# Decoder layer on one core: parts of the batch loop in another order, and masked reductions for units of four heads

## The diff under test

`masked_by_reduction` now holds for every unit from the fourth batch on (`WIDE` is 3): for the units of four heads TensorE's mask product is left out and VectorE makes four masked reductions of 128 columns in place of one reduction of 4 x 128. Parts that were one call (products of cross-attention, statistics, normalisations, the splitting of the maxima, routing choices and places, deviations) become several calls with a further argument, and `step` of all five engines lists them in another order. `begin` and `finish` call the smaller parts mostly in the old order; `statistics1(6, 0)` is called at the end of VectorE's `begin`, and `cross_den(B - 3, ...)` at the start of GpSimd's `finish`. Shown are the mask, one of the split parts, and `step` of TensorE, VectorE and GpSimd; SyncE's and ScalarE's are changed in the same way.

```diff
         def masked_by_reduction(b, kind):
-            return b >= WIDE and kind > 0
+            return b >= WIDE
             ...
-            def cross_scores(k, u):
+            def cross_scores(k, u, z):
                 if not live(k):
                     return
                 t, hf = UNITS[u]
-                if u == 0:
-                    pe.wait_ge(s["q2_lo_done"], k + 1)
-                    if k == 0:
-                        pe.wait_ge(s["alpha_max"], 12 * WIDE)
-                        pe.wait_ge(s["p_exp"], 12 * (WIDE - 1))
-                after(pe, "xexp_done", 4 * k + u)
-                if u < 2:
-                    pe.wait_ge(s["info_lo_done"], 2 * k + u + 1)
-                if u == 1:
-                    pe.wait_ge(s["info_hi_done"], 3 * k + 3)
+                if z == 0:
+                    if u == 0:
+                        pe.wait_ge(s["q2_lo_done"], k + 1)
+                        if k == 0:
+                            pe.wait_ge(s["alpha_max"], 12 * WIDE)
+                            pe.wait_ge(s["p_exp"], 12 * (WIDE - 1))
+                    after(pe, "xexp_done", 4 * k + u)
+                    if u < 2:
+                        pe.wait_ge(s["info_lo_done"], 2 * k + u + 1)
+                    if u == 1:
+                        pe.wait_ge(s["info_hi_done"], 3 * k + 3)
                 q = slice(t * P, (t + 1) * P)
-                pieces = ((0, 512), (512, H0)) if hf == 0 else ((H0, H0 + 512),)
-                for c, (m0, m1) in enumerate(pieces):
+                if z == 0 or hf == 0:
+                    m0, m1 = ((0, 512), (512, H0))[z] if hf == 0 else (H0, H0 + 512)
                     for n, (a, b) in enumerate(((q2_hi, info_hi), (q2_hi, info_lo), (q2_lo, info_hi))):
-                        mm = pe.matmul(ps[:, c, 0:m1 - m0], lhsT=a[:, q], rhs=b[:, m0:m1], start=(n == 0), stop=(n == 2))
-                if hf == 1:
+                        mm = pe.matmul(ps[:, z, 0:m1 - m0], lhsT=a[:, q], rhs=b[:, m0:m1], start=(n == 0), stop=(n == 2))
+                else:
                     mm = pe.matmul(ps[:, 1, 0:TAIL], lhsT=q2[:, q], rhs=info_tail[:], start=True, stop=True)
-                mm.then_inc(s["xs_ps"], 1)
+                if z == 1:
+                    mm.then_inc(s["xs_ps"], 1)
             ...
             def step(i):
                 f, g, j, k, l = i + 1, i - 1, i - 2, i - 3, i - 4
-                cross_values(l, 3)
+                cross_values(l, 3, 0)
+                cross_values(l, 3, 1)
                 out_T(j, 0)
+                scores(i, 0)
                 cross_transposes(k, 0, 0)
-                scores(i, 0)
-                cross_scores(k, 1)
                 out_T(j, 1)
+                cross_scores(k, 1, 0)
+                cross_scores(k, 1, 1)
                 scores(i, 1)
                 cross_transposes(k, 0, 1)
                 value_heads(i)
-                cross_values(k, 0)
+                cross_values(k, 0, 0)
+                cross_values(k, 0, 1)
                 scores(i, 2)
                 value_sums(i)
                 cross_transposes(k, 1, 0)
                 scores(i, 3)
                 norms_T(i)
-                cross_scores(k, 2)
+                cross_scores(k, 2, 0)
+                cross_scores(k, 2, 1)
                 on_T(i)
                 scores(i, 4)
+                values(g, 0)
+                out_proj(j)
                 cross_transposes(k, 1, 1)
-                out_proj(j)
                 scores(i, 5)
                 query_key(i)
-                values(g, 0)
                 scores(i, 6)
+                values(g, 1)
                 gate_logits(i)
                 cross_transposes(k, 2, 0)
                 scores(i, 7)
-                values(g, 1)
+                cross_scores(k, 3, 0)
+                cross_scores(k, 3, 1)
                 scores(i, 8)
-                cross_scores(k, 3)
+                xn2_T(i)
+                cross_values(k, 1, 0)
+                cross_transposes(k, 2, 1)
                 scores(i, 9)
-                cross_values(k, 1)
-                xn2_T(i)
+                cross_query(j)
+                cross_values(k, 1, 1)
+                cross_values(k, 2, 0)
                 scores(i, 10)
-                cross_transposes(k, 2, 1)
-                cross_query(j)
-                cross_values(k, 2)
+                cross_values(k, 2, 1)
                 cross_transposes(k, 3, 0)
+                cross_scores(j, 0, 0)
                 scores(i, 11)
+                cross_transposes(k, 3, 1)
                 ranks(i)
-                cross_scores(j, 0)
+                cross_scores(j, 0, 1)
                 values(g, 2)
                 values(g, 3)
                 maxima_T(i)
-                cross_transposes(k, 3, 1)
             ...
             def step(i):
                 f, g, j, k, l = i + 1, i - 1, i - 2, i - 3, i - 4
+                heads_out(g, 0)
                 alpha_max(i, 7)
                 gate_shift(l)
-                heads_out(g, 0)
                 alpha_max(i, 8)
                 cross_max(k, 3)
+                choices(l, 0)
+                cross_min(k)
                 alpha_max(i, 9)
-                cross_min(k)
-                choices(l)
+                choices(l, 1)
+                query_low(j)
+                choices(l, 2)
                 alpha_max(i, 10)
-                query_low(j)
+                choices(l, 3)
+                choices(l, 4)
+                choices(l, 5)
                 alpha_max(i, 11)
-                negative_maxima(i)
-                places(l)
+                places(l, 0)
+                negative_maxima(i, 0)
+                places(l, 1)
+                negative_maxima(i, 1)
+                places(l, 2)
+                negative_maxima(i, 2)
+                negative_maxima(i, 3)
+                statistics1(f + 2, 1)
+                negative_maxima(i, 4)
                 cross_rec(k)
                 cross_max(j, 0)
                 heads_out(g, 1)
-                cross_add(k)
+                places(l, 3)
+                cross_add(k, 0)
                 head_sums(g, 0)
+                cross_add(k, 1)
                 alpha_max(f, 0)
-                statistics3(k)
+                statistics3(k, 0)
                 head_sums(g, 1)
+                statistics3(k, 1)
                 cross_max(j, 1)
-                head_rec(g)
                 alpha_max(f, 1)
                 value_heads(f)
+                if i < B - 1:
+                    statistics1(i + 4, 0)
+                choices(l, 6)
                 alpha_max(f, 2)
+                choices(l, 7)
+                head_rec(g)
+                choices(l, 8)
+                places(l, 4)
                 alpha_max(f, 3)
                 cross_max(j, 2)
                 alpha_max(f, 4)
                 self_add(g)
+                statistics2(g, 0)
                 alpha_max(f, 5)
-                statistics2(g)
+                statistics2(g, 1)
                 alpha_max(f, 6)
-                statistics1(f + 2)
             ...
@@ -2276,46 +2458,65 @@
                 f, g, j, k, l = i + 1, i - 1, i - 2, i - 3, i - 4
                 masked(g, 8)
                 masked(g, 9)
+                if i > STEPS[0]:
+                    cross_den(k, 0)
                 masked(g, 10)
                 masked(g, 11)
+                weights_lo(f)
+                if i > STEPS[0]:
+                    cross_den(k, 1)
+                residual(g)
                 cross_weight(k)
                 row_inputs(l)
                 info_low(j, 1)
+                deviation1(f + 2, 0)
+                deviation1(f + 2, 1)
+                masked_sums(i, 0)
+                masked_sums(i, 1)
                 masked(i, 0)
-                masked_sums(i)
-                deviation3(k)
+                deviation3(k, 0)
+                deviation3(k, 1)
+                deviation3(k, 2)
+                deviation1(f + 2, 2)
+                masked(i, 1)
+                masked(i, 2)
                 normal_heads(g)
-                masked(i, 1)
-                residual(g)
-                weights_lo(f)
-                masked(i, 2)
                 send_rows(l)
                 masked(i, 3)
                 masked(i, 4)
                 masked(i, 5)
-                deviation2(g)
+                deviation2(g, 0)
+                deviation2(g, 1)
+                deviation2(g, 2)
                 split_rest(f + 1, 0)
+                split_rest(f + 1, 1)
                 info_low(g, 0)
-                split_rest(f + 1, 1)
-                deviation1(f + 2)
                 masked(i, 6)
+                cross_diff(j)
                 masked(i, 7)
-                cross_diff(j)
-                cross_den(j)
```

More of the change, by code:

```diff
@@ L1280, in finish @@
                 cross_query(B - 1)
[L1281 to L1284, removed]
+                cross_values(B - 2, 2, 0)
+                cross_values(B - 2, 2, 1)
+                cross_scores(B - 1, 0, 0)
```

(201 more changed lines are left out.)

424 lines of the change are left out of this document (244 added, 180 removed).

## The program it belongs to

```python
x = x + attn(layernorm(x))          # 16 heads of 8
#   att = (q @ k.T) / sqrt(8); att = softmax(att * tril(ones, k=-1)); out = att @ v; out @ Wr + br
#   the mask multiplies: a masked score is 0 and still takes part in the softmax
x = x + xattn(layernorm(x), ctx)    # ctx: 16 x 1601 x 128
#   q = x @ W.T + b; softmax(q @ ctx.T) @ ctx
x = x + moe(layernorm(x))           # 8 experts, the best 2 of each token, and a shared one
#   softmax of x @ gate_w.T; top 2 of scores + gate_bias; silu(x @ w1.T) * (x @ w3.T) @ w2.T
```

## Baseline

| | before |
|---|---|
| median of 3 runs | 724.73 us (724.09 to 727.35) |
| profiled execution: its time, its span | 724.85 us, 723.1 us |
| busy PE (TensorE), PEld (its weight loads) | 643.5 us (89%), 489.6 us (68%) |
| busy ACT (ScalarE), POOL (GpSimd), DVE (VectorE) | 471.1 (65%), 465.2 (64%), 436.1 us (60%) |
| instructions | 17439 |
| mask products (L835) in 210 to 410 us of the trace | 27, 390 ns each |
| plain reductions of four heads (L1784) in the same stretch | 27, 692 ns each |

### Profiler output for the unedited kernel

How to read it: one execution, slowest core, us unless ns; L and a number is a source line. 1 busy time by engine, 2 the same in 40 slices (tenths; PEclk the granted TensorE clock), 3 DMA queues, 4 the chain that set the end, 5 groups by cost and what they waited for, 6 DMA issues and landing times.

```text
span 723.1 us, 17439 instructions
## 1 busy us (share of the span) xinstructions
PE 643.5 (89%) x5426; PEld 489.6 (68%) x5426; DVE 436.1 (60%) x1476; ACT 471.1 (65%) x1106; POOL 465.2 (64%) x784
## 2 busy tenths in 40 slices
PE   5878799989999999999999999999995898889894
PEld 2344567767677676776767767678784687778674
DVE  2365667867778777787777867746555332223237
ACT  3354587877878878788777887777862354556440
POOL 4345475787877878779787786676654165555564
PEclk9778999999999999999999999999998999999998
DMA  4924436244252452624526245132204232222119
GB/s 143 230 49 118 101 96 190 65 131 149 66 173 47 148 149 64 175 62 133 149 64 175 58 138 148 38 108 93 61 27 105 63 86 79 85 72 66 41 57 312
DMA packets 65114, 77.98 MB, mean 108 GB/s; under 512 B 9314, under 2 KB 50679, under 8 KB 64896
## 3 DMA queue, kind: packets, MB, share of 16 engines
q1 hardware_dynamic: 59884, 67.70, 33.7%
q0 software_dynamic: 4352, 8.47, 3.9%
q10 hardware_dynamic: 788, 0.69, 0.4%
HBM read 54.30 MB, written 22.64 MB: 106 GB/s over the span
## 4 chain that ended last, share of the span: by engine, by line
PE 57%; issue 11%; POOL 7%; DMA 6%; DVE 6%; ACT 6%; SPq 4%; another core or an unknown queue 2%; POOLq 0%; ACTq 0%; DVEq 0%
PE banks L1088 9%; PE banks L1050 7%; PE banks L337 7%; PE banks L1070 4%; PE banks L359 3%; PE banks L823 3%; PE banks L825 3%; DMA qst<-q_parts 2%; PE banks L348 2%; PE banks L867 2%; PE banks L835 2%; PE banks L889 1%; POOL prob L2237 1%; DMA k_stack<-parts 1%
## 5 line engine op out<-in xcount | busy, mean ns | idle before, releaser
L1503 ACT ACTIVATE prob<-banks 128x512 f32<-128x512 f32 x192 | 114.7, 601 | 61.1 <-PE banks L828 59.5
L2237 POOL TENSOR_SCALAR_AFFINE_SELECT prob<-prob 128x256 f32<-128x256 f32 (+1 forms) x192 | 91.9, 498 | 55.8 <-ACT prob L1503 55.3
L1088 PE MATMUL banks<-info,xprobT 128*128 128x128 f32 (+1 forms) x832 | 104.0, 276 | 0.9 <-issue 0.6
L1088 PEld LDWEIGHTS banks<-info,xprobT 128*128 128x128 f32 (+1 forms) x832 | 100.4, 192 | 2.7 <-issue 1.0
L1779 DVE CUSTOM_DVE_ANT_0 masked<-banks,mask 128x256 f32<-128x256 f32 x208 | 78.8, 416 | 20.5 <-PE banks L823 19.6
L2262 POOL DMA_INDIRECT sorted_rows<-row,place x64 | 64.2, 1003 | 24.5 <-issue 18.7
L1819 DVE TENSOR_REDUCE xmax<-banks 128x1 f32<-128x896 f32 x64 | 63.0, 985 | 26.9 <-PE banks L1050 18.3
L524 DVE TENSOR_TENSOR xprobT<-banks,xprob 128x512 f32<-128x512 f32 x36 | 24.9, 692 | 86.6 <-ACT xprob L429 59.3
L1784 DVE TENSOR_REDUCE mx<-banks 128x4 f32<-128x512 f32 x64 | 44.1, 689 | 52.1 <-PE banks L835 48.5
L828 PE MATMUL banks<-qst,kst 51*128 51x128 bf16 (+1 forms) x512 | 75.2, 250 | 0.1
L1070 PE MATMUL banks<-cst,xprob 128*128 128x128 f32 (+1 forms) x416 | 70.6, 283 | 1.3 <-issue 0.6
(11 more groups left out here) (206 smaller groups left out, 1650.3 us busy)
## 6 DMA issues: line engine op xcount, KB each, us to landing
infoT<-in_ctxT SPq DMA_DIRECT2D x16, 800.5 KB, 5.5
info<-in_ctx SPq DMA_DIRECT2D x16, 448.0 KB, 3.7
kst<-k_stack SPq DMA_DIRECT2D x31, 192.0 KB
info<-in_ctx SPq DMA_DIRECT2D x16, 320.0 KB
q_parts<-parts SPq DMA_DIRECT2D x31, 96.0 KB, 2.3
k_stack<-parts SPq DMA_DIRECT2D x31, 96.0 KB, 2.3
qst<-q_parts SPq DMA_DIRECT2D x31, 96.0 KB
infoT<-sorted_rows SPq DMA_DIRECT2D x36, 65.0 KB
```

The costliest lines, as they stand in the source:

```text
L1088: mm = pe.matmul(ps[:, V_BANK, u * P:(u + 1) * P], lhsT=xprobT[hf][0:w, m - blocks[0], :], rhs=info[0:w, m, :], start=(m == blocks[0]), st ...
L1503: act.activation(prob[n % 2][:, kind * 512:(kind + 1) * 512], ps[:, gamma_bank_of(b, v), :], ACT.Exp, scale=SCALE).then_inc(s["p_exp"], 1)
L2237: pool.affine_select(out=w, in_=w, compare_op=ALU.is_gt, fill=0.0, base=0, pattern=[[0, 4 if kind == 2 else 2], [1, P]], channel_multiplie ...
```

## Forecast, written ahead of the run

The prediction took TensorE to bound the batch loop. Of the 12.0 us from 52 mask products left out it took 11.7, with nothing for the new order: 724.7 - 11.7 = 713 us, 8 in 10 between 702 and 725.

## Measured

Run time went up by 6.8%.

The changed kernel takes 775.48 us (median of 10 runs, 770.27 to 783.8) beside 724.9 us before; the ratio is 1.0684 (95% interval 1.0652 to 1.0716). It is 6.8% slower, about 50 us; forecast were 713 us.

A forecast was written before the change was run, and what follows sets the result against it.

The forecast's parts named there:

- TensorE bounds the loop: In batch passes 3 to 15, TensorE sets the pace: busy 95.38 of 100 us, GpSimd 79.03, VectorE 75.66.
- Leaving out 52 mask products: On TensorE, batches 3 to 15: four products fewer per batch, 0.23 us back for each, 12.0 us in all.
- Four masked reductions: On VectorE, four-head units: about 1.0 us in place of one reduction of 0.68, 1.4 us more a pass.
- VectorE stays behind TensorE: In each pass VectorE would go from about 22.7 to 24.1 us of 30, still well behind TensorE.
- The rival: VectorE frees the single score bank late, 0.5 us more waiting for each of 52 units: 739 us; slower had 0.12.
- I count nothing for: Long groups spread between score units: could win or lose some of TensorE's 18 us idle time; counted as nothing.
- the sign: Whole kernel: forecast faster, 713 us from 724.7; faster by over 0.5% had 0.75, within 0.5% 0.13, slower 0.12.

## Afterwards

### Why the prediction was wrong

The prediction was 713 us, 8 in 10 between 702 and 725, with 0.12 for slower. Measured were 775.48 us, ratio 1.0684.

- **TensorE bounds the loop.** It is the busiest engine (95 of 100 us before), and a gap on it did lengthen the pass. But busy 95% did not mean that work taken from it shortens the pass.
- **Leaving out 52 mask products gives back 12 us on the path that sets the end.** Wrong. With the mask change alone in the old order the kernel took 1.0087 of the time before (1.0045 to 1.0129), with most passes of 29.8 to 29.9 us as before. TensorE's share fell to 92 to 94 of 100 us, and the freed 0.23 us per unit turned into waits, 0.5 to 0.8 us a time ahead of the gate's logits for ScalarE's copy of queries and keys. From the first to the sixteenth `on_T`, a group of transposes that comes once a batch, it took 445.7 us against 441.0, of which one stretch of 6.8 us at half clock can explain 3.4; from there to the end it took 220.6 us against 215.3, on another chip, and why was not followed up.
- **Four masked reductions take about 1.0 us, and VectorE stays behind TensorE.** Right: 0.93 us, and with the mask alone VectorE went from 75.7 to 79.3 busy us in the 100 us from 110 us. The rival (a score bank that comes free too late, 739 us) did not happen: the masked reductions are not the loss.
- **"I count nothing for" the new order.** This is the step that failed, and with it the sign. The order alone, with the old mask, made the kernel 1.0764 (1.0691 to 1.0838) of before.

The main cause of the 50 us is one call in TensorE's list. The new order puts `values(g, 0)`, a group of 0.8 us, ahead of `out_proj`, the output projection, beside GpSimd's indirect writes of the routed rows. There TensorE's signal for the finished projection reached VectorE 2.13 us late (median; 11 of 12 recorded signals over 0.5 us late), so the residual addition came late, `query_key` (the next batch's query and key products) waited for it, and TensorE stood still for 2.1 to 2.2 us in seven passes of the loop and for 1.4 us in two. Behind six of the seven its clock fell to 1.2 GHz: of 51.2 us at half clock in the loop 37.5 begin there, and there are none before. With this call alone put back the kernel was at 1.0234 (1.0162 to 1.0306), no signal of the projection was over 0.02 us late, and 3.4 us were left at half clock. That is 4.5 of the 6.8 points. GpSimd's writes have their part in it. With these moved to a later place and TensorE's new list kept, the signals of the values and of the projection were at most 0.05 us late and this gap was gone; the kernel was at 1.0662 all the same, with a gap of 3.1 us ahead of a group of transposes, since other work now stood behind the writes. With useless products in the gap the order and the late signal stayed the same, the clock held at 1.00 from 210 to 510 us, and the ratio was 1.0453 (1.0394 to 1.0511): of some 33 us about 17 are the clock's (12 to 22 by the intervals). The Trainium skill, TensorE: Matmul & The Clock Gate, "Terms", counts the loss as the time at low clock times one half; for the 47.8 us of half clock that went when the gap was filled this is 23.9 us, an estimate by that page, and the measured 17 us are under it.

Of the remaining 2.3 points 0.9 are there with the mask alone. With SyncE's list put back too, the ratio was 1.0109 (1.0054 to 1.0163). The wait that was suspected, 0.9 us ahead of a pass's first scores, did not go away with that. It is for the rows of the maxima. In the kernel before and in the one with both put back alike, the first scores start 2.9 us after TensorE has made the maxima, 0.2 us behind the landing of the rows; TensorE's new list gives it two groups of transposes less to do meanwhile, so it stands 0.86 us (median) in place of 0.29. No run put these groups back, so their price is not measured. SyncE's changed list made the rows later by some 3 us in all, which is less than the 1.25 points between the two kernels; the rest stays open.

Could the page before have shown it? In part. It shows each engine's load and not how close two chains run. Of the chain projection, addition, `query_key` the change put a group of eight and eight matmuls in front, 0.8 us, without moving its end: that was in the diff. The late signals could not be read from the page. In the trace before, ScalarE's exponential came about 0.8 us after its scores' record beside the last row write of some passes, and the projection's signal was 0.9 and 1.9 us late in two passes, but from 210 to 510 us TensorE never stood still for over 0.8 us.

### What to carry to other kernels

A list order is a change of its own and not a neutral wrapper: where a diff reorders engines that signal each other many times a pass, price for each moved call the chain that starts behind it, and widen the range if that can't be done. Work taken from an engine that is busy 95% need not shorten the loop: here it came back as waits for other engines; test it alone before counting it. A gap on TensorE can cost nearly twice its length (here nine gaps ahead of one group, 17.9 us in all, went together with some 33 us of time), so look at the granted clock next to each new gap, and when a wait has no releaser in the profile, compare the waiting engine's start with the end of what it waits for. Where an engine waits for its own results to come back through a DMA (2.9 us here from the maxima to the scores), count what the new order leaves it to do meanwhile.

### What the runs showed of the hardware

- TensorE's completion signals can come late while GpSimd issues indirect writes: 0.5 to 2.9 us, with up to three groups' signals then within about 0.12 us (267.77 to 267.89). In the loops of all eight kernels every recorded signal over 0.5 us late was due between 1.3 us after the start of the first of four such writes (about 1 us each) and 0.45 us after the end of the last; away from them signals came at most 0.05 us late in the kernels before and after. Signals of VectorE and ScalarE in the same stretch were on time (265.24 and 265.22 for instructions that ended at 265.22 and 265.21). The lateness moved with the writes when these were moved. It is not the mere overlap: with `values(g, 0)` put back the projection ran beside the third write and was told at once. Whether the products themselves or only their signals were held, and what decides it, stays open; the products' ends in a profile are modelled.
- The record of an indirect write ends before its data have landed: the last ended at 266.98 us, and its semaphore's last raises came from 268.12 to 268.31. The Trainium skill, Perfetto Trace Analysis, "DMA Instruction — SWDGE (GPSIMD)", says that the profiled end is that of the descriptors' writing and not of the transfer; this trace agrees.
- The changed kernel's loop has nine gaps of over 2 us on TensorE; with eight of them, between 0.5 us ahead of the gap's end and 1.3 us behind it, began a stretch of 3.4 to 10.2 us at half clock, and behind one, of 2.20 us, none. The ninth such stretch came behind a gap of 1.45 us.
